# A macaron block on one core: one accumulation per first bank, rest products under a plain If, and reordered engine queues

## The chip, the core and the metric

The kernel runs on one NeuronCore of a Trainium2 chip. Five engines with a queue each work on it: TensorE (PE in the rows; its weight loads are PEld), VectorE (DVE), ScalarE (ACT), GpSimd (POOL) and SyncE (SP, which here only issues DMAs). Each runs its queue in the order of the code; semaphores tie the queues to one another. The metric is the device time in microseconds of one execution.

## The reference

1024 tokens (4 sequences of 256) of width 256 in float32. Two feed-forward blocks with quantized weights (hidden size 704) enclose an attention block that is a gated linear scan:

```python
def qlinear(x, wq, scale):  return x @ ((wq - 128.0) * scale[:, None]).T
def ffn(x):                 return qlinear(silu(qlinear(x, wq_gate, s_gate)) * qlinear(x, wq_up, s_up), wq_down, s_down)
def attn(x):
    gate = sigmoid(x @ Wf.T);  i_in = silu(x @ Wi.T) * (1 - gate)
    o = scan(o_t = gate_t * o_{t-1} + i_in_t);  g = x @ Wg.T
    return (g * rsqrt(mean(g * g) + 1e-5) * g_norm_weight * o * sigmoid(o)) @ Wo.T
x = x + 0.5 * ffn(layernorm(x));  x = x + attn(layernorm(x));  x = x + 0.5 * ffn(layernorm(x))
```

## The kernel before

**Tiles and pairs.** The tokens are 8 tiles of 128, or 4 pairs p of 256 (one sequence each), or 2 groups g of 512. `s` is 0, 1, 2 for the three layer norms, `f` is 0, 1 for the two feed-forwards. For each pair, VectorE takes statistics (`layer_stats`, `layer_variance`), POOL raises to the power -1/2 (`layer_rstd`), VectorE makes `layer_shift`, ACT or VectorE normalises to `xn`, TensorE transposes (`transposes(s, p)`, into `xt_ps`), and the transposed tokens are split in two float32r parts: `xt_hi` (a cast, ACT's `xt_high`) and `xt_lo`, what the cast lost (VectorE's `xt_low`). Every product is made of the high part and then the low part, for accuracy.

**Feed-forward.** The gate and up weights are 11 units m of 128 columns. `gate_up_high` multiplies a unit with xt_hi of a group (2 matmuls of 512 columns), `gate_up_low` with xt_lo (2 more) and then counts `unit_done`. Each two units give one silu (ACT, `silu_gate`) and one product h (VectorE, `h_product`); h too is split, by ACT (`h_high`, for the last half chunk also `tail_copy`) and by POOL or VectorE (`h_lo`; the table H_LO_BY_DVE says which run on VectorE). `down_begin(f, p)` and `down_end(f, p)` are the 8 and 14 matmuls of 256 columns of the second product; `ffn_evac` and `add_ffn` bring it back into x.

**Attention.** `attn_unit(p, j)` is 12 matmuls of 256 columns (j = 0, 1, 2: f, i, g). ACT makes tanh and the forget gate in the bank itself, VectorE `gate_input`, `scan` and `gated_output`, POOL or VectorE the low part a_lo (`gated_lo`), TensorE `mean_square` and `out_pair`.

**Exactness.** The integer weights less 128 are exact in the high part as long as they are small. So a flag is computed on the chip: ACT sums the squares of a weight piece (`check_squares`), POOL takes the maximum (`check(i)`), and TensorE's sequencer loads it (`load_flag`). Only where it is 2^24 or more are the products with the rest of the weights (`weight_rest`) made. With the inputs here the flag is below, so the rest products are branched over.

**Banks.** A unit takes a bank of PSUM, 4 in a ring, and may start (`bank_free`) once the silu or the h that reads the bank's older unit is done. The first six units take the ring and the two `pair_ps` banks. They don't wait for 512 tokens: `early_high(p, m)` and `early_low(p, m)` work on one pair of 256 tokens, one half of the bank each, each half an accumulation of its own. The products of pair 1's low part (12 matmuls) stand in the If on flag 0; the Else redoes all six units with the rest products.

**Order.** What runs when is written out by hand in each engine's list of calls: POOL at lines 387 to 438, ACT 568 to 680, VectorE 885 to 1013, TensorE 1241 to 1369. In the views a line is mostly that of a helper: 1068 early products, 1100 and 1106 high and low unit products, 1155 the second product, 1062 attention, 1040 transposes.

## Time and profile before

| | |
|---|---|
| Median of 3 runs | 107.57 us (106.81 to 107.77) |
| Profiled execution, its own time | 107.38 us |
| Its span in the profile | 105.5 us |
| Busy in the span: PE, DVE, ACT, POOL | 99.6, 81.1, 71.7, 55.1 us |
| Matmuls (PE instructions) | 656 |

The span is what the profile covers; the time has about 2 us around it. A busy TensorE is not one at its peak: matmuls overlap, so what counts is how far apart they start. An idle time shown in brackets behind a row is the engine's wait ahead of it, with what ended it ("issue" is a wait for nothing that the profile shows, such as the sequencer's own work).

### The profile page before, as it was taken

Reading aid. Unit: us, or ns where it says so; the run is one execution under the profiler, and the core shown is the slowest. Engines: PE = TensorE matmul, PEld = TensorE weight load, DVE = VectorE, ACT = ScalarE, POOL = GpSimd, SP = SyncE. Lnnn points to the kernel's source line nnn. Section 1 sums busy time; section 2 is a strip of 40 time slices with the busy share of each in tenths; the row PEclk is TensorE's granted clock in tenths of the full one; section 3 lists DMA queues with packets and bytes.
Section 4 is the critical chain, followed back from the end, with each engine's and each line's share of the span. In section 5 each row is a group of like instructions: output and inputs, shape, how many; then the busy total and the mean of one; then the engine's idle time right before and its main releaser. Section 6 shows DMA issues by size and latency. Waiting matters only on the chain.

```text
span 105.5 us, 1997 instructions
## 1 busy us (share of the span) xinstructions
PE 99.6 (94%) x656; PEld 89.6 (85%) x656; DVE 81.1 (77%) x185; ACT 71.7 (68%) x131; POOL 55.1 (52%) x62
## 2 busy tenths in 40 slices
PE   6989899999999899999999999999999999999970
PEld 6969778777988699999999999888887888889970
DVE  0599799889999976989788998898766538446651
ACT  5099899999664974957777579842889799067000
POOL 3221986853439994054360925705072976945640
PEclk9999999999999999999999999999999999999999
DMA  2999950000000000000000000000000000000155
GB/s 76 270 353 380 370 237 12 0 6 0 3 3 6 0 0 0 6 0 0 0 0 6 0 0 3 0 6 0 3 0 0 6 0 0 0 6 0 49 172 182
DMA packets 3517, 5.69 MB, mean 54 GB/s; under 512 B 432, under 2 KB 2608, under 8 KB 3376
## 3 DMA queue, kind: packets, MB, share of 16 engines
q1 hardware_dynamic: 3504, 5.51, 15.2%
q8 instruction: 9, 0.15, 0.5%
q14 instruction: 4, 0.03, 0.1%
HBM read 4.46 MB, written 1.05 MB: 52 GB/s over the span
## 4 chain that ended last, share of the span: by engine, by line
PE 68%; ACT 9%; DVE 6%; DMA 5%; issue 4%; SPq 3%; POOL 2%; DVEq 0%; ACTq 0%
PE ring L1062 17%; PE pair_ps L1155 14%; PE ring L1100 12%; PE ring L1106 12%; PE pair_ps L1062 7%; DMA w_gu_raw<-w_gu_in 5%; PE xt_ps L1040 5%; ACT hp L507 2%; ACT silu_g L498 2%; ACT xn L475 2%; POOL rstd L354 1%; SPq L268 1%; PE xt_ps L1155 1%; DVE w_o L791 1%; ACT squares L457 1%
## 5 line engine op out<-in xcount | busy, mean ns | idle before, releaser
L361 POOL TENSOR_TENSOR hp<-h,hp 128x512 fp32r<-128x512 f32 x18 | 25.1, 1408 | 14.0 <-ACT hp L507 14.0
L1106 PE MATMUL ring<-xt_lo,w_gu 128*128 128x512 f32 x76 | 24.3, 401 | 0.0
L1100 PE MATMUL ring<-xt_hi,w_gu 128*128 128x512 f32 x76 | 23.8, 394 | 0.1
L1155 PEld LDWEIGHTS pair_ps<-w_dn,hp 128*128 128x128 f32 x165 | 21.0, 191 | 1.3 <-issue 0.8
L1155 PE MATMUL pair_ps<-w_dn,hp 128*128 128x256 f32 x165 | 21.9, 285 | 0.2 <-ACT hp L517 0.2
L749 DVE SCALAR_TENSOR_TENSOR h<-ring,scales,silu_g 128x512 f32<-128x512 f32 (+1 forms) x23 | 17.0, 748 | 5.9 <-ACT silu_g L498 3.9
L498 ACT ACTIVATE silu_g<-ring,scales 128x512 f32<-128x512 f32 (+1 forms) x23 | 15.7, 685 | 6.8 <-PE ring L1106 6.7
L354 POOL TENSOR_TENSOR rstd<-var_eps,neg_half 128x2 f32<-128x2 f32 x12 | 9.0, 750 | 16.8 <-DVE var_eps L702 16.6
L1100 PEld LDWEIGHTS ring<-xt_hi,w_gu 128*128 128x128 f32 x76 | 14.0, 188 | 3.4 <-issue 0.5
L1106 PEld LDWEIGHTS ring<-xt_lo,w_gu 128*128 128x128 f32 x76 | 13.2, 189 | 2.8 <-issue 0.7
L475 ACT ACTIVATE xn<-x,shift,rstd 128x256 f32<-128x256 f32 x20 | 10.9, 595 | 5.5 <-DVE shift L729 5.4
L1062 PE MATMUL ring<-xt_hi,w_at_hi 128*128 128x256 f32 x48 | 14.0, 292 | 0.0
L1062 PE MATMUL ring<-xt_hi,w_at_lo 128*128 128x256 f32 x48 | 13.6, 282 | 0.0
L1062 PE MATMUL ring<-xt_lo,w_at_hi 128*128 128x256 f32 x48 | 13.6, 282 | 0.0
L507 ACT CAST hp<-h 128x512 fp32r<-128x512 f32 x20 | 12.0, 616 | 2.0 <-DVE h L749 1.9
L695 DVE BATCH_NORM_STATS2 stats<-x 128x6 f32<-128x256 f32 x24 | 9.1, 417 | 2.5 <-DMA x<-x_in 2.0
L1062 PEld LDWEIGHTS ring<-xt_hi,w_at_hi 128*128 128x128 f32 x48 | 9.2, 191 | 0.4 <-issue 0.2
L1062 PEld LDWEIGHTS ring<-xt_lo,w_at_hi 128*128 128x128 f32 x48 | 9.2, 191 | 0.0
L1062 PEld LDWEIGHTS ring<-xt_hi,w_at_lo 128*128 128x128 f32 x48 | 9.2, 191 | 0.0
L736 DVE TENSOR_TENSOR xt_lo<-xt_ps,xt_hi 128x512 fp32r<-128x512 f32 x11 | 7.4, 683 | 1.5 <-ACT xt_hi L482 1.5
L482 ACT CAST xt_hi<-xt_ps 128x512 fp32r<-128x512 f32 x11 | 6.4, 582 | 2.0 <-PE xt_ps L1040 1.9
L1040 PE MATMUL xt_ps<-ident,xn 128*128 128x128 f32 x44 | 6.7, 276 | 0.4 <-ACT xn L475 0.4
(86 smaller groups left out, 162.9 us busy)
## 6 DMA issues: line engine op xcount, KB each, us to landing
w_gu_raw<-w_gu_in SPq DMA_DIRECT2D x4, 256.0 KB, 4.1
w_at_raw<-w_attn_in SPq DMA_DIRECT2D x1, 1024.0 KB, 10.3
x<-x_in SPq DMA_DIRECT2D x3, 256.0 KB, 4.1
w_dn_raw<-w_down_in SPq DMA_DIRECT2D x1, 768.0 KB, 7.3
out<-x SPq DMA_DIRECT2D x3, 256.0 KB, 2.3
w_gu_raw<-w_gu_in SPq DMA_DIRECT2D x1, 384.0 KB, 5.5
x<-x_in SPq DMA_DIRECT2D x2, 128.0 KB, 2.1
out<-x SPq DMA_DIRECT2D x2, 128.0 KB, 2.2
```

Source lines behind the costliest of these rows:

```text
L354: pool.tensor_tensor(rstd[:, pair_tiles(p)], var_eps[:, pair_tiles(p)], neg_half[:, :], ALU.pow).then_inc(rstd_ready, 1)
L361: pool.tensor_tensor(hp[:, FULL + c, cols], h32[:, n % SLOTS, :], hp[:, c, cols].bitcast(F32), ALU.subtract).then_inc(h_lo_by_pool, 1)
L475: last = act.activation(xn[:, t, :], x[:, t, :], ACT.Identity, bias=shift[:, t:t + 1], scale=rstd[:, t:t + 1])
L498: act.activation(silu_g[rows(c), n % SLOTS, :], row(bank(u))[src, :], ACT.Silu, scale=scales[src, c:c + 1]).then_inc(silu_ready, 1)
L507: act.copy(hp[:, c, cols], h32[:, n % SLOTS, :]).then_inc(h_hi_ready, 1)
L695: dve.bn_stats(stats[:, t, :], x[:, t, :]).then_inc(stats_done, 1)
L749: dve.scalar_tensor_tensor(out=h32[r, n % SLOTS, :], in0=row(bank(u))[r, :], scalar=scales[r, HC + c:HC + c + 1], in1=silu_g[r, n % SLOTS, :],
L1040: last = pe.transpose(xt_ps[p % 2][:, k, t * P:(t + 1) * P], xn[:, 2 * p + t, k * P:(k + 1) * P], ident[:, :])
L1062: last = pe.matmul(ps, w, v, start=(j == 0), stop=(j == len(parts) - 1))
L1100: pe.matmul(row(bank((f, g, m))), w_gu[:, m, k, :], xt_hi[:, k, cols], start=(k == 0), stop=False)
L1106: last = pe.matmul(row(bank((f, g, m))), w_gu[:, m, k, :], xt_lo[:, k, cols], start=False, stop=(k == KD - 1))
L1155: last = pe.matmul(ps, hp[:, part, cols], w_dn[:, c, :], start=(part == 0), stop=(part == HPARTS - 1))
```

## The change

1. **First banks.** Only the very first product of a bank has the start flag, so both pairs are one accumulation. Of pair 1's 12 low products, six (k = 0) move ahead of flag 0, between the high products; then the flag is loaded, the rest products of all six units stand under an If without Else, and the other six (`early_end`) follow, each closing its unit. `close_begun` and `first_units_again` are gone.
2. **Who does what.** cast(0) moves from ACT to POOL, cast(2) from VectorE to ACT, low(2) from VectorE to POOL, `attn_weights_low(1)` from POOL to VectorE; five more h_lo run on VectorE, among others; the adds of (0, 2) and (1, 0) move to POOL.
3. **Order.** All four lists change. The core:

```diff
-ADD_BY_DVE = ((0, 0), (0, 1), (0, 2), (1, 0))
-H_LO_BY_DVE = (2, 4, 5, 11, 17, 23)
+ADD_BY_DVE = ((0, 0), (0, 1))
+H_LO_BY_DVE = (3, 4, 5, 6, 11, 16, 17, 19, 21, 22, 23)
...
+            def early_step(part, p, m, k):
+                first = part is xt_hi and (p, k) == (0, 0)
+                return pe.matmul(bank((0, 0, m))[:, p, :], w_gu[:, m, k, :], part[:, k, pair_cols(p)], start=first,
+                                 stop=(part is xt_lo and (p, k) == (1, KD - 1)))
...
+            def early_end(m):
+                early_step(xt_lo, 1, m, KD - 1).then_inc(unit_done, 1)
+
+            def rest_of_early(wide_weights):
+                with pe.If(wide_weights >= EXACT_BITS):
+                    for m in range(EARLY):
+                        weight_rest(0, 0, m)
...
             head_bits = load_flag(0)
-            with pe.If(head_bits < EXACT_BITS):
-                early_low(1, 0)
...
-                early_low(1, 5)
-            with pe.Else():
-                first_units_again()
-            gate_up_high(0, 0, 6)
+            rest_of_early(head_bits)
+            early_end(0)
...
+            early_end(5)
             transposes(0, 2)
+            gate_up_high(0, 0, 6)
             gu_bits = load_flag(1)
             gate_up_low(0, 0, 6, gu_bits)
...
-            gate_up_high(0, 1, 4)
+            gate_up(0, 1, 4, gu_bits)
+            gate_up_high(0, 1, 5)
             down_begin(0, 0)
-            gate_up_low(0, 1, 4, gu_bits)
-            gate_up_high(0, 1, 5)
+            gate_up_low(0, 1, 5, gu_bits)
+            gate_up(0, 1, 6, gu_bits)
             dn_bits = load_flag(2)
             down_end(0, 0, dn_bits)
...
-            transposes(1, 0)
             gate_up(0, 1, 9, gu_bits)
             gate_up(0, 1, 10, gu_bits)
+            down(0, 1, dn_bits)
+            down_begin(0, 2)
+            transposes(1, 0)
+            down_end(0, 2, dn_bits)
             attn_unit(0, 0)
             attn_unit(0, 1)
-            down(0, 2, dn_bits)
             attn_unit(0, 2)
             down_begin(0, 3)
             transposes(1, 1)
             down_end(0, 3, dn_bits)
-            attn_unit(1, 1)
             mean_square(0)
             transposes(1, 2)
             attn_unit(1, 0)
+            attn_unit(1, 1)
             attn_unit(1, 2)
```

On POOL, `cast_down(0)` now stands ahead of `layer_rstd(0, 3)` and `low(2)` behind it; `check(2)` stands ahead of the h_lo of group 1. On ACT, `xt_high(0, 2)` stands ahead of `h_high(0, 0, 0)`, `attn_weights_high(0)` ahead of `tail_copy(0, 0)`, and `tanh_of_f(0)` ahead of `normalise(1, 1)`. On VectorE, `scale_w_o` moves from ahead of h_product(0, 1, 1) to behind scan(0) and xt_low(1, 1).

TensorE's queue at the second flag (TENSOR_LOAD), from the end of the first flag's branch on; L1100 and L1114 are unit 6's high half, L1040 the transposes of pair 2. Before:

```order
L1272 UNCONDITIONAL_BRANCH
L1100 MATMUL ring<-xt_hi,w_gu 128x512 x2
L1040 MATMUL xt_ps<-ident,xn 128x128 x4
L1239 TENSOR_LOAD max_sq
L1239 ISA x2
L1122 COMPARE_AND_BRANCH
```

And in the changed kernel, where the L1068 rows are the six closing products:

```order
L1102 UNCONDITIONAL_BRANCH
L1068 MATMUL ring<-xt_lo,w_gu 128x256 x4
L1068 MATMUL pair_ps<-xt_lo,w_gu 128x256 x2
L1040 MATMUL xt_ps<-ident,xn 128x128 x4
L1114 MATMUL ring<-xt_hi,w_gu 128x512 x2
L1239 TENSOR_LOAD max_sq
L1239 ISA x2
L1136 COMPARE_AND_BRANCH
```

The transposes moved from behind unit 6's high half to ahead of it; between that half and the load nothing is left.

TensorE's queue around transposes(1, 0) (L1040). Before, where L1106 is the low half of unit (0, 1, 8), and L1100 and L1106 behind are units (0, 1, 9) and (0, 1, 10):

```order
L1122 UNCONDITIONAL_BRANCH
L1106 MATMUL ring<-xt_lo,w_gu 128x512 x2
L1040 MATMUL xt_ps<-ident,xn 128x128 x4
L1100 MATMUL ring<-xt_hi,w_gu 128x512 x2
L1122 COMPARE_AND_BRANCH
L1117 MATMUL ring<-xt_hi,w_gu_lo 128x512 x2
L1117 MATMUL ring<-xt_lo,w_gu_lo 128x512 x2
L1122 UNCONDITIONAL_BRANCH
L1106 MATMUL ring<-xt_lo,w_gu 128x512 x2
L1100 MATMUL ring<-xt_hi,w_gu 128x512 x2
```

In the changed kernel, where the L1155 rows are down(0, 1), the first eight of down(0, 2), and the rest of it:

```order
L1120 MATMUL ring<-xt_lo,w_gu 128x512 x2
L1155 MATMUL pair_ps<-w_dn,hp 128x256 x10
L1161 COMPARE_AND_BRANCH
L1165 MATMUL pair_ps<-w_dn_lo,hp 128x256 x11
L1161 UNCONDITIONAL_BRANCH
L1155 MATMUL pair_ps<-w_dn,hp 128x256 x11
L1161 COMPARE_AND_BRANCH
L1165 MATMUL pair_ps<-w_dn_lo,hp 128x256 x11
L1161 UNCONDITIONAL_BRANCH
L1155 MATMUL pair_ps<-w_dn,hp 128x256 x9
L1040 MATMUL xt_ps<-ident,xn 128x128 x4
L1155 MATMUL pair_ps<-w_dn,hp 128x256 x2
```

The transposes moved behind the last units, behind down(0, 1) and behind the beginning of down(0, 2).

VectorE's queue in the attention stage of the changed kernel: L820 is gate_input(0), L829 scan(0), L734 xt_low(1, 1), L789 scale_w_o, L806 an eviction, L838 gated_output(0), L796 the rest of the output weights:

```order
L820 SCALAR_TENSOR_TENSOR inp<-ring,inp 128x512
L727 TENSOR_SCALAR shift<-mean_var,rstd 128x1 x2
L829 SCALAR_TENSOR_TENSOR state<-ring,inp 128x256 x2
L734 TENSOR_TENSOR xt_lo<-xt_ps,xt_hi 128x2x256
L789 TENSOR_SCALAR w_o<-w_at_raw,scales 128x256 x2
L806 SCALAR_TENSOR_TENSOR delta<-pair_ps,s_down 128x512
L838 TENSOR_TENSOR state<-ring,inp 128x512
L796 TENSOR_TENSOR w_at_lo<-w_o,w_at_hi 128x512
L693 BN_STATS stats<-x 128x6 x2
```

In the queue of before, scale_w_o stands here instead, behind the first attention weights' rest and ahead of h_product(0, 1, 1) and the eviction of pair 0:

```order
L782 SCALAR_TENSOR_TENSOR w_dn_lo<-w_dn_raw,w_dn 128x768
L798 TENSOR_TENSOR w_at_lo<-w_at_raw,w_at_hi 128x512
L791 TENSOR_SCALAR w_o<-w_at_raw,scales 128x256 x2
L749 SCALAR_TENSOR_TENSOR h<-ring,scales,silu_g 128x512
L808 SCALAR_TENSOR_TENSOR delta<-pair_ps,s_down 128x512
L815 TENSOR_TENSOR x<-x,delta 128x512
```

The two scale_w_o rows moved from the first feed-forward into the attention stage.

## Rows read from the trace of the kernel before

**Rows 1.** The page: busy time by engine, and the granted TensorE clock in 40 slices.

```profile
PE 99.6 (94%) x656; PEld 89.6 (85%) x656; DVE 81.1 (77%) x185; ACT 71.7 (68%) x131; POOL 55.1 (52%) x62
...
PEclk9999999999999999999999999999999999999999
```

**Rows 2.** The chain that ended last: start us, us, what, 10.9 to 14 us.

```profile
10.96 0.27 POOL max_sq L342
11.24 0.68 POOL rstd L354
...
12.32 1.01 ACT xn L475 x2
13.33 0.67 ACT silu_g L498
```

**Rows 3.** TensorE's timeline: start us, us, engine, line, operation, count, [idle before].

```profile
11.27 0.64 PE L1068 MATMUL pair_ps<-xt_hi,w_gu 128*128 128x256 f32 x4
12.29 1.22 PE L1068 MATMUL ring<-xt_lo,w_gu 128*128 128x256 f32 x8 [0.38 <-issue]
...
14.67 0.60 PE L1040 MATMUL xt_ps<-ident,xn 128*128 128x128 f32 x4
15.23 0.73 PE L1106 MATMUL ring<-xt_lo,w_gu 128*128 128x512 f32 x2
```

**Rows 4.** The timeline of weight loading (PEld) at the two flags.

```profile
12.28 0.42 PEld L1068 LDWEIGHTS ring<-xt_lo,w_gu 128*128 128x128 f32 x3 [0.58 <-issue]
...
15.22 0.30 PEld L1106 LDWEIGHTS ring<-xt_lo,w_gu 128*128 128x128 f32 x2 [0.20 <-issue]
```

**Rows 5.** TensorE's timeline at the first unit of the second group.

```profile
20.41 0.73 PE L1106 MATMUL ring<-xt_lo,w_gu 128*128 128x512 f32 x2
```

**Rows 6.** TensorE's timeline at down_end(0, 0).

```profile
25.63 0.63 PE L1100 MATMUL ring<-xt_hi,w_gu 128*128 128x512 f32 x2
26.44 2.07 PE L1155 MATMUL pair_ps<-w_dn,hp 128*128 128x256 f32 x14 [0.19 <-ACT hp L517]
```

**Rows 7.** The same chain, 27 to 40 us.

```profile
27.60 0.97 DVE w_o L791
...
29.25 0.66 DVE h L749
...
36.37 0.46 PE ring L1100 x2
...
37.29 2.95 PE ring L1062 x24
```

**Rows 8.** TensorE's timeline at transposes(1, 0).

```profile
33.73 0.63 PE L1106 MATMUL ring<-xt_lo,w_gu 128*128 128x512 f32 x2
34.78 0.66 PE L1040 MATMUL xt_ps<-ident,xn 128*128 128x128 f32 x4 [0.42 <-ACT xn L475]
```

**Rows 9.** Timelines of VectorE and TensorE in the attention stage.

```profile
46.37 0.69 DVE L736 TENSOR_TENSOR xt_lo<-xt_ps,xt_hi 128x512 fp32r<-128x512 f32 x1 [0.20 <-ACT xt_hi L482]
...
47.36 0.35 PE L1062 MATMUL ring<-xt_hi,w_at_hi 128*128 128x256 f32 x1
...
48.03 1.26 DVE L831 TENSOR_TENSOR_SCAN state<-ring,inp 128x256 f32<-128x256 f32 x2
...
49.61 0.36 PE L1062 MATMUL ring<-xt_hi,w_at_hi 128*128 128x256 f32 x1
...
59.53 0.48 PE L1062 MATMUL pair_ps<-w_at_hi,hp 128*128 128x256 f32 x2
...
66.83 0.47 PE L1062 MATMUL pair_ps<-w_at_hi,hp 128*128 128x256 f32 x2
```

**Rows 10.** Timelines of POOL and VectorE, 12.5 to 15.4 us.

```profile
12.72 1.34 POOL L354 TENSOR_TENSOR rstd<-var_eps,neg_half 128x2 f32<-128x2 f32 x1
...
14.04 1.35 POOL L324 TENSOR_SCALAR w_dn<-w_dn_raw 128x768 fp32r<-128x768 int32 x1
...
12.55 2.15 DVE L769 SCALAR_TENSOR_TENSOR w_gu_lo<-w_gu_raw,w_gu 128x768 fp32r<-128x768 int32 x3
```

More of the change, by code:

```diff
@@ L614, in _ @@
             h_high(0, 1, 5)
+            normalise(1, 0)
             tail_copy(0, 1)
-            attn_weights_high(GATES)
+            xt_high(1, 0)
+            tanh_of_f(0)
+            forget_gate(0)
+            silu_of_i(0)
             normalise(1, 1)
-            silu_of_i(0)
-            tanh_of_f(0)
             square_of_g(0)
-            forget_gate(0)
             xt_high(1, 1)
             normalise(1, 2)
-            silu_of_i(1)
-            silu_of_o(0)
-            xt_high(1, 2)
-            tanh_of_f(1)
-            gated_high(0)
-            forget_gate(1)
+            silu_of_o(0)
+            attn_weights_high(GATES)
+            xt_high(1, 2)
+            gated_high(0)
+            tanh_of_f(1)
+            forget_gate(1)
+            silu_of_i(1)
             square_of_g(1)
@@ L637, in _ @@
             forget_gate(2)
+            xt_high(1, 3)
             square_of_g(2)
+            normalise(2, 0)
             silu_of_o(2)
-            normalise(2, 0)
             tanh_of_f(3)
@@ L894, in _ @@
             normalise(0, 1)
-            cast(2)
+            low(0)
             layer_stats(0, 2)
@@ L936, in _ @@
             layer_stats(1, 1)
[L937 to L938 removed]
             layer_variance(1, 1)
+            layer_stats(1, 2)
             layer_shift(1, 1)
[L941 to L944 removed]
             layer_variance(1, 2)
             gate_input(0)
+            layer_shift(1, 2)
+            scan(0)
             xt_low(1, 1)
[L948 removed]
+            scale_w_o()
```

226 lines of the change are left out of this document (104 added, 122 removed).

## Prediction

> **What bounds the kernel now.** I read the page first: TensorE is busy 94% of the span, at the full granted clock in all 40 slices, and the next engine, VectorE, 77% [rows 1]. So TensorE's own order of work is the bound, and only two things can move the time: the matmuls' number and the holes between them. In the straight line (no Else, no weight rests) the change neither adds nor removes a matmul: the six first units still get 48 matmuls of 256 columns. What is left are the holes. I then went through TensorE's timeline and asked, wherever the next row starts later than the rows before it need (0.23 us for 512 columns, from 0.46 for two; 0.12 for 256, from 2.95 for 24 [rows 7]), what released it. The holes that matter lie ahead of 68 us. In order:
>
> (a) The first flag. The check on POOL ends at 10.96 + 0.27 = 11.23 us [rows 2]; the first matmul behind the flag starts at 12.29 after 0.38 us of idle [rows 3], its weight load after 0.58 [rows 4]. So load, compare and branch take about 1.05 us from the check's end. The 12 closing matmuls are out by 13.8, but unit 6 starts only near 14.1: its bank waits for the first silu, which ACT ran at 13.33 to 14.00 behind normalise(0, 2) (12.32 to 13.33), and this behind rstd(0, 2), which follows the check on POOL [rows 2]. Then comes the second flag's load: unit 6's low half waits until 15.23, with 0.20 us of idle weight loading in front [rows 3, 4].
> (b) The low half of unit (0, 1, 0), at 20.41, waits for xt_lo(0, 3) and loses only about 0.1: its row lasts 0.73 us where that of 25.63, of the same two matmuls, lasts 0.63 [rows 5, 6].
> (c) down_end(0, 0) starts at 26.44 on ACT's tail_copy: 0.81 us after the two matmuls of 25.63, which need 0.46. About 0.35 is lost [rows 6].
> (d) transposes(1, 0) waits for ACT's xn: TensorE stands still 0.42 by the row, and 0.59 is lost against a dense line (33.73 + 0.46 = 34.19, and the row begins at 34.78) [rows 8]. The chain before it goes through VectorE's scale_w_o (27.60 until the next step's 29.25), which holds up all behind it there [rows 7].
> (e) attn(1, 1) at 47.36 comes 0.3 after the end of its xt_lo (46.37 + 0.69) and loses 0.2; (f) out_pair(1) at 59.53 and (g) out_pair(2) at 66.83, both on POOL's a_lo, lose 0.2 each [rows 9].
>
> **The change, part by part.**
> *First banks.* One start flag per bank, and six closing matmuls (k = 0 of pair 1) stand ahead of the flag: 6 x 0.12 = 0.72 us of work that can run while the flag is loaded. In before, TensorE was through at 11.27 + 0.64 = 11.91 [rows 3]; now it has work until about 12.5, past 12.29. The hole at the flag (0.4 to 0.5) closes, and the other six closers are done near 13.3 in place of 13.8. But the next step doesn't get earlier: silu(0, 0, 0) still starts at 13.33, since the check, rstd(0, 2) and normalise(0, 2) follow the same weight piece in the same order. transposes(0, 2) now fills that pause (xn lands at 13.33) instead of standing behind unit 6, where it took 15.23 - 14.67 with the wait, 0.45 without [rows 3]. But it was also the cover of the second flag's load. If the sequencer takes that load up only once unit 6 is through its silu wait (about 14.1), 1.05 us later is 15.15, against 15.23. The load's bounds are nothing (its check was through by 12.72, when POOL began the next row [rows 10]) and 1.05 us. I take the upper, as the only figure here that times a load from a known start: 0.1 for all of (a), with 0 and 0.55 as its ends.
>
> The Trainium skill (Runtime: NRT & Kernel Launch, Instruction fetch mechanics) puts a register load at about 200 ns per register. By that, (a) would give about 0.5, and the sum below would be 1.85. The row's 1.05 us speaks against it, though it holds a compare and a branch too.
>
> *(b).* low(2) leaves VectorE for POOL, and one of the two xt_lo goes ahead of two h products; ahead of the second still stand, from rstd(0, 3) on, one shift, three h products, the other xt_lo and low(3), about 4.4 us. It is needed at about 20.0, so rstd(0, 3) must end by 15.6. On POOL that rstd now stands behind cast_down(0), which can begin between 12.7 (POOL is free) and 14.0 (its DMA had landed by then) and took 1.35; rstd takes 0.68 to 1.34 [rows 2, 10]. So it ends between 14.8 and 16.7. The ends are +0.1 and -0.8; I take half of the hole, 0.05, since the middle (15.7) is about what is needed.
>
> *(c).* down_end(0, 0) moves behind the low half of unit (0, 1, 5) and the whole of (0, 1, 6): three halves, 1.4 us more cover. On ACT one more cast of 512 columns comes ahead of tail_copy, no longer than a silu's 0.67 [rows 2]. 1.4 - 0.67 is more than 0.35. I take 0.35, with 0 as the lower end.
>
> *(d).* Units (0, 1, 9) and (0, 1, 10) (1.85 us) and down_begin(0, 2) (0.95) now stand ahead of transposes(1, 0), and scale_w_o (1.65) is out of its chain. 2.8 us of cover against a hole of 0.59: I take 0.55. This is the surest term.
>
> *(e) to (g).* Behind transposes(1, 1), mean_square(0) and transposes(1, 2) now run before the unit that needs it, 0.8 us against 0.22: I take 0.2. For (f) the cover is the same as before, and for (g) mean_square(2) moves ahead of transposes(2, 0): half of the two, 0.2.
>
> *Edits at nothing.* cast(0) and the first squares change places between POOL and ACT; what that may hold up ahead of the flag, the silu wait at 14.1 swallows. The h_lo that move from POOL to VectorE, and the adds that move back, lie behind a dense TensorE; if that cover went, each would cost about an xt_lo's 0.69 us once [rows 9]. The branch now jumps over 24 matmuls in place of 60.
>
> Sum: 0.1 + 0.05 + 0.35 + 0.55 + 0.2 + 0.2 = 1.45. Against the profiled execution (107.38, of which the span is 105.5) that is 105.9. The median of the runs shown is 107.57, 0.19 above it, so 106.1 against the median.
>
> **The rivals.**
> *A short load.* The second flag costs nothing, all of (a) is won: 0.45 more, 105.7. For it: its check is long through. Against it: 0.20 us of idle in front of the very load in before, with twice the cover.
>
> *The attention stage gives it back.* VectorE gets scale_w_o (1.65) there, and ACT's attn_weights_high(GATES) now waits for scale_w_o, with xt_high(1, 2) queued behind it. Step by step I have xt_lo(1, 2) about 0.3 us ahead of attn(2, 1), which needs it. If that fails by a little, (e) to (g) and 0.5 more are lost: 107.0.
>
> *Slower.* The same place, but VectorE as late against TensorE as before. There scan(0) ran 48.03 to 49.29, and attn(1, 0), which takes its bank, began at 49.61 [rows 9]. In the new order xt_low(1, 1), scale_w_o, an eviction, gated_output, a weight rest, stats and variance stand between scan(0) and the end of xt_low(1, 2): about 0.65 + 1.65 + 0.6 + 0.6 + 0.6 + 0.7 + 0.4 = 5.2 us, an estimate from an xt_lo row's 0.69 less what rows overlap [rows 9] for each 512-column step. TensorE has two units (2.9 us by 24 in 2.95 [rows 7]) between the one that needs scan(0) and the one that needs xt_lo(1, 2). So it would stand still 2.3 us, and 3 if POOL slows scale_w_o: 108.4 to 109.1. It decides as soon as scan(0) ends less than 2.3 us ahead of the unit that takes its bank. Against it: tanh_of_f(0) no longer stands behind normalise(1, 1) on ACT, so scan(0) should end more than 3 us ahead.
>
> *A shared port.* POOL's rstd took 1.34 us while VectorE made three weight rests (12.55 to 14.70 [rows 10]), and 0.68 before [rows 2]. low(2) on POOL now meets VectorE's low(3) and h products, and cast_down(0) and rstd(0, 3) meet low(4). If all run at their slow figures, (b) turns to -0.8 and (c) is lost: 107.3, that is, no change. The Trainium skill states such a rule (Advanced Engine Details and Errata, VectorE Performance Modes): VectorE's second SBUF port is shared with GpSimd, and their instructions block each other. The trace agrees by the 1.34 against 0.68.
>
> **How the numbers follow.** Forecast (106.1, own range 105.5 to 106.8) 0.50; short load (105.7) 0.10; attention stage (107.0) 0.18; shared port (107.3) 0.12; slower (108.4 to 109.1) 0.10. The range 105.1 to 107.6 leaves out the slower case and little else. A measurement of this kernel tells about 1% from no change, that is below 106.5 or above 108.6. Faster takes most of the forecast (0.41), the short load (0.10) and a little of the third case (0.03): 0.54; slower 0.08; the rest, 0.38, is within 1%.
>
> **What would show it.** Right: no idle in front of the first closer behind the flag (near 12.5 us); transposes(0, 2) near 13.4 and unit 6 near 14.1; its low half not before 15.0, with idle weight loading ahead of it; transposes(1, 0) near 36 without a wait; the first unit of the second feed-forward near 67 in place of 68.3, and the same distance from there to the end. Wrong: unit 6's low half at 14.6 (short load); a wait of ACT for scale_w_o of over 1 us with TensorE idle at attn(2, 1) (slower); unit (0, 1, 0)'s low half after 20.4 (shared port); or any hole over 0.4 us that I did not name.

## The result and the profile after

The changed kernel takes **106.94 us** (median of 20 runs, 106.54 to 107.42) against 107.47 us of the kernel before, measured beside it: a ratio of **0.9958** (0.9939 to 0.9978). A second measurement of the same two gave 0.993 (0.9903 to 0.9956). So the change won 0.5 to 0.8 us, where I had forecast 1.45. The time of 106.94 lies inside the range, outside the forecast's own range (105.5 to 106.8), and within the 1% that the prediction counted as no change; the second median, 106.69, lies just inside the forecast's own range. Every ratio in this document leaves out executions over 1.5% above the fastest of their kernel, which were two of six and two of seven in experiment 9 and none elsewhere.

The page of the changed kernel, busy time by engine:

```profile
PE 99.4 (95%) x656; PEld 90.7 (86%) x656; DVE 84.6 (81%) x187; ACT 71.8 (68%) x131; POOL 51.0 (49%) x61
```

The share of TensorE hardly moved [rows 1]; the holes changed places. The first place is the start. TensorE's timeline of the changed kernel at the two flags (compare [rows 3]):

```profile
13.23 0.64 PE L1068 MATMUL ring<-xt_lo,w_gu 128*128 128x256 f32 x4
...
13.95 0.60 PE L1040 MATMUL xt_ps<-ident,xn 128*128 128x128 f32 x4
14.44 0.70 PE L1114 MATMUL ring<-xt_hi,w_gu 128*128 128x512 f32 x2
15.40 0.73 PE L1120 MATMUL ring<-xt_lo,w_gu 128*128 128x512 f32 x2 [0.25 <-issue]
```

No idle stands before the first closer behind the flag (13.23), the transposes fill the wait for the first silu (13.95), and the second flag's load, which lost its cover, leaves a hole: the two matmuls of 14.44 need 0.46 us, the next start at 15.40, so 0.50 is lost (experiments 9 and 11 move the load and close it). Unit 6's low half comes 0.17 us later than in [rows 3].

The second place is the end of the first feed-forward. The chain that ended last, from there to the second feed-forward (start us, us, what; compare [rows 7]):

```profile
35.31 0.63 ACT tail_hi L510
35.95 1.10 DVE hp L757
37.09 1.65 DVE w_at_lo L796
...
40.31 4.54 PE ring L1062 x36
...
48.76 5.76 PE ring L1062 x48
```

From 33 to 40 us the chain leaves TensorE and runs mostly through VectorE. From 40.31 on it is TensorE alone, until the first unit of the second feed-forward (68.26). TensorE's timeline in that stretch (compare [rows 8]):

```profile
32.91 3.75 PE L1155 MATMUL pair_ps<-w_dn,hp 128*128 128x256 f32 x30
37.10 0.66 PE L1040 MATMUL xt_ps<-ident,xn 128*128 128x128 f32 x4 [0.43 <-ACT xn L473]
37.83 1.99 PE L1155 MATMUL pair_ps<-w_dn,hp 128*128 128x256 f32 x14
```

Thirty matmuls of 256 columns at 0.12 us from 32.91 end near 36.5: 0.6 us of hole before transposes(1, 0). The transposes need 0.45, so 0.28 is lost before down_end(0, 2), and its 14 matmuls end near 39.5 while the first attention unit starts at 40.31: 0.8 more. That is **1.7 us of holes** in three places, where I had forecast none and before had 0.59.

The first of the three waits for ACT's xn(1, 0). ACT's timeline, first before, then the changed kernel:

```profile
33.63 1.09 ACT L475 ACTIVATE xn<-x,shift,rstd 128x256 f32<-128x256 f32 x2 [1.44 <-DVE shift L729]
```

```profile
35.95 1.09 ACT L473 ACTIVATE xn<-x,shift,rstd 128x256 f32<-128x256 f32 x2
```

TensorE comes to the transposes 2.32 us later than before (36.51 against 34.19), but xn comes 2.32 us later too, so the hole is 0.59 as before. The change had moved this chain back in two queues: on VectorE, layer_shift(1, 0) went from ahead of h_product(0, 1, 3) to behind h_product(0, 1, 5); on ACT, normalise(1, 0) went from ahead of h_high(0, 1, 2) to behind h_high(0, 1, 5).

The rows on the two engines behind those holes (VectorE and POOL, changed kernel):

```profile
31.22 2.58 POOL L361 TENSOR_TENSOR hp<-h,hp 128x512 fp32r<-128x512 f32 x2 [1.13 <-ACT hp L505]
...
32.70 1.13 DVE L700 TENSOR_SCALAR var_eps<-mean_var 128x2 f32<-128x2 f32 x1
...
35.21 1.30 POOL L361 TENSOR_TENSOR hp<-h,hp 128x512 fp32r<-128x512 f32 x1 [0.60 <-ACT hp L505]
...
35.95 1.10 DVE L757 TENSOR_TENSOR hp<-h,tail_hi 64x512 fp32r<-64x512 f32 x1 [0.32 <-ACT tail_hi L510]
...
36.46 1.73 POOL L349 TENSOR_TENSOR w_at_lo<-w_at_raw,w_at_hi 128x512 fp32r<-128x512 f32 x1
...
37.09 1.65 DVE L796 TENSOR_TENSOR w_at_lo<-w_at_raw,w_at_hi 128x512 fp32r<-128x512 f32 x1
```

Read the ends, not the starts. VectorE's 32.70 is a step on two numbers a partition; it ends at 33.83, just after POOL's two rows (31.22 + 2.58 = 33.80). VectorE's 35.95 can go only when POOL's 35.21 is over (36.51); 0.54 later it ends (37.05). POOL's 36.46 has waited for it and ends 1.14 after (38.19). VectorE's 37.09 has waited for that and ends 0.55 after (38.74). The two engines seem to take turns, and the recorded lengths hold the waits for each other: none of them is shown as idle time. This gave **theory S**: VectorE's steps on SBUF (the on-chip memory) and POOL's block each other here, and the change, which splits the attention weights' rests over both engines (one on each, side by side), makes them meet on the chain. Its rival, **theory Q**: VectorE's and ACT's queues are simply in an unlucky order there, with too much ahead of xn(1, 0) and xt_low(1, 0).

### The profile page after: what moved, and what is told of

Same layout as the page of the kernel before. It is cut to its first block, busy times and chain, and to the rows that moved or that the text cites. A ratio compares the mean times of both kernels' runs of the same rounds, so it can differ in the third digit from the quotient of the medians.

```text
span 105.1 us, 1997 instructions
## 1 busy us (share of the span) xinstructions
PE 99.4 (95%) x656; PEld 90.7 (86%) x656; DVE 84.6 (81%) x187; ACT 71.8 (68%) x131; POOL 51.0 (49%) x61
## 3 DMA queue, kind: packets, MB, share of 16 engines
HBM read 4.46 MB, written 1.05 MB: 52 GB/s over the span
## 4 chain that ended last, share of the span: by engine, by line
PE 89%; DVE 6%; issue 2%; ACT 1%; DVEq 0%
PE ring L1120 17%; PE ring L1114 17%; PE ring L1062 17%; PE pair_ps L1155 14%; PE pair_ps L1062 7%; PE pair_ps L1020 5%; PE xt_ps L1040 4%; PE ring L1068 4%; PE pair_ps L1068 2%; DVE w_at_lo L796 2%; DVE h L747 1%; PE xt_ps L1155 1%; DVE hp L757 1%; PE xt_ps L1030 1%; DVE delta L806 1%
## 5 line engine op out<-in xcount | busy, mean ns | idle before, releaser
L361 POOL TENSOR_TENSOR hp<-h,hp 128x512 fp32r<-128x512 f32 x13 | 17.7, 1371 | 12.4 <-ACT hp L505 12.4
L1114 PE MATMUL ring<-xt_hi,w_gu 128*128 128x512 f32 x76 | 23.7, 393 | 0.0
L1155 PE MATMUL pair_ps<-w_dn,hp 128*128 128x256 f32 x165 | 21.5, 284 | 0.1
L1155 PEld LDWEIGHTS pair_ps<-w_dn,hp 128*128 128x128 f32 x165 | 20.8, 191 | 0.9 <-issue 0.5
L1114 PEld LDWEIGHTS ring<-xt_hi,w_gu 128*128 128x128 f32 x76 | 14.1, 188 | 3.0
L354 POOL TENSOR_TENSOR rstd<-var_eps,neg_half 128x2 f32<-128x2 f32 x12 | 8.4, 698 | 16.2 <-DVE var_eps L700 15.9
L473 ACT ACTIVATE xn<-x,shift,rstd 128x256 f32<-128x256 f32 x20 | 10.9, 596 | 0.8 <-DVE shift L727 0.7
L367 POOL TENSOR_TENSOR x<-x,delta 128x512 f32<-128x512 f32 x5 | 6.5, 1293 | 9.9 <-DVE delta L806 9.9
L734 DVE TENSOR_TENSOR xt_lo<-xt_ps,xt_hi 128x512 fp32r<-128x512 f32 x11 | 7.5, 686 | 1.9 <-ACT xt_hi L480 1.8
```

The costliest lines, as they stand in the source:

```text
L354: pool.tensor_tensor(rstd[:, pair_tiles(p)], var_eps[:, pair_tiles(p)], neg_half[:, :], ALU.pow).then_inc(rstd_ready, 1)
L361: pool.tensor_tensor(hp[:, FULL + c, cols], h32[:, n % SLOTS, :], hp[:, c, cols].bitcast(F32), ALU.subtract).then_inc(h_lo_by_pool, 1)
L473: last = act.activation(xn[:, t, :], x[:, t, :], ACT.Identity, bias=shift[:, t:t + 1], scale=rstd[:, t:t + 1])
L734: dve.tensor_tensor(xt_lo[:, :, pair_cols(p)], xt_ps[p % 2][:, :, :], xt_hi[:, :, pair_cols(p)].bitcast(F32), ALU.subtract).then_inc(xt_lo ...
L1114: pe.matmul(row(bank((f, g, m))), w_gu[:, m, k, :], xt_hi[:, k, cols], start=(k == 0), stop=False)
L1155: last = pe.matmul(ps, hp[:, part, cols], w_dn[:, c, :], start=(part == 0), stop=(part == HPARTS - 1))
```

## The experiments

Times are medians. Each ratio is against the kernel before, run beside it.

**1. All rests of the attention weights on VectorE.** One more 128x512 step on the engine that is late:

```
-AT_LO_BY_DVE = (0, 1, 3)
+AT_LO_BY_DVE = (0, 1, 2, 3)
 (POOL)     h_lo(0, 1, 4)
-           attn_weights_low(2)
 (VectorE)  attn_weights_low(1)
+           attn_weights_low(2)
```

> The changed kernel, with the third attention weight's rest (attn_weights_low(2)) moved from POOL to VectorE, right behind attn_weights_low(1): VectorE gets one 128x512 step more ahead of xt_low(1, 0), POOL one less. Theory S (the two engines take turns at a shared port): in after VectorE's h_lo(0, 1, 5) took 1.10 and attn_weights_low(1) 1.65 us beside POOL's rows at 35.21 and 36.46, against 0.68 alone; without POOL's row both of VectorE's steps take about 0.7 and end near 38.4 in place of 38.74, although they are two; xt_low(1, 0) and attn(0, 0) come 0.1 to 0.4 us sooner (attn(0, 0) near 40.0). Theory Q (VectorE's queue is simply too long there): the extra step costs its 0.6 to 0.7 us, attn(0, 0) comes near 40.9, the time rises by about as much as is not absorbed later, 0.3 to 0.6 us: near 107.4.

Measured: **106.10 us**, ratio 0.9881 (0.9853 to 0.9908). Its timeline on VectorE and TensorE:

```profile
36.88 1.29 DVE L795 TENSOR_TENSOR w_at_lo<-w_at_raw,w_at_hi 128x512 fp32r<-128x512 f32 x2
38.20 0.69 DVE L805 SCALAR_TENSOR_TENSOR delta<-pair_ps,s_down 128x512 f32<-128x512 f32 x1
38.81 0.68 DVE L733 TENSOR_TENSOR xt_lo<-xt_ps,xt_hi 128x512 fp32r<-128x512 f32 x1
...
36.88 0.66 PE L1040 MATMUL xt_ps<-ident,xn 128*128 128x128 f32 x4 [0.43 <-ACT xn L472]
37.61 1.99 PE L1155 MATMUL pair_ps<-w_dn,hp 128*128 128x256 f32 x14
39.59 0.36 PE L1062 MATMUL ring<-xt_hi,w_at_hi 128*128 128x256 f32 x1
```

Two steps take 1.29 us where one had taken 1.65, and xt_low(1, 0) follows at 38.81 in place of 39.38. From unit 6's low half to the first attention unit it is 39.59 - 15.18 = 24.41 us, against 40.31 - 15.40 = 24.91. More work on the late engine made it earlier: S, and against Q as the cause of the third hole, which shrank from 0.8 to 0.3 us. The first two holes, 0.59 ahead of 36.88 and 0.28 ahead of 37.61, are what they were.

**2. Both on POOL**, the reverse: attn_weights_low(1) goes back to POOL, ahead of attn_weights_low(2).

```
-AT_LO_BY_DVE = (0, 1, 3)
+AT_LO_BY_DVE = (0, 3)
 (POOL)     h_lo(0, 1, 4)
+           attn_weights_low(1)
            attn_weights_low(2)
```

> The changed kernel with attn_weights_low(1) put back on POOL, ahead of attn_weights_low(2), as in before: both on one engine again, this time on the slower one. Theory S: it is the splitting of the two over engines that take turns at one port which costs; with both on POOL VectorE has xt_lo(1, 0) ready near 39.1 and POOL ends the second rest between 39.0 and 39.8, so attn(0, 0) starts near 39.5 to 39.8 (40.31 in the changed kernel) and the time falls to 106.2 to 106.6. Rival (POOL is the slow engine for this work, 1.73 us a piece as in the changed kernel): the two end at 36.46 + 2 x 1.73 = 39.9, attn(0, 0) starts near 40.1, and the time stays at 106.7 to 107.0.

Measured: 106.17 us, ratio 0.9874 (0.9848 to 0.99). POOL's, VectorE's and TensorE's timeline:

```profile
36.76 2.98 POOL L349 TENSOR_TENSOR w_at_lo<-w_at_raw,w_at_hi 128x512 fp32r<-128x512 f32 x2
...
38.70 0.69 DVE L735 TENSOR_TENSOR xt_lo<-xt_ps,xt_hi 128x512 fp32r<-128x512 f32 x1 [0.62 <-ACT xt_hi L481]
...
39.95 0.28 PE L1062 MATMUL ring<-xt_hi,w_at_hi 128*128 128x256 f32 x1
```

VectorE now idles before xt_low, and the first attention unit stands 39.95 - 15.68 = 24.27 us behind unit 6's low half. Both on one engine, whichever, is 0.5 to 0.8 us better (against the changed kernel's two medians, 106.94 and 106.69) than one on each. The splitting cost that much. Here too the first two holes stay (transposes(1, 0) at 37.38, 0.43 us of idle for xn in front), and only the third closes.

**3. The normalise chain first**, the edit by theory Q:

```
 (VectorE)  h_product(0, 1, 4)
+           layer_shift(1, 0)
            h_product(0, 1, 5)
-           layer_shift(1, 0)
 (ACT)      h_high(0, 1, 4)
+           normalise(1, 0)
            h_high(0, 1, 5)
-           normalise(1, 0)
```

> The changed kernel with the normalise chain of pair (1, 0) moved ahead: on VectorE its shift goes ahead of h_product(0, 1, 5), on ACT its normalise goes ahead of the cast of h (0, 1, 5). Theory Q (queue order): xn is there 0.8 us sooner (near 36.2 in place of 37.04), transposes(1, 0) starts without a wait near 36.5, down_end(0, 2) near 37.5 and attn(0, 0) 0.3 to 0.6 us sooner; time 106.4 to 106.7. Theory S (shared port): the first hole (0.61) closes, but xt_low(1, 0) still stands behind VectorE's steps that POOL blocks, so attn(0, 0) stays within 0.15 us of 40.31 counted from the same first unit, and the time within 0.15 us of the changed kernel's 106.94.

Measured: 107.03 us, ratio 0.9964 (0.9947 to 0.9982): as the changed kernel. Its timeline:

```profile
36.30 0.60 PE L1040 MATMUL xt_ps<-ident,xn 128*128 128x128 f32 x4
38.18 1.99 PE L1155 MATMUL pair_ps<-w_dn,hp 128*128 128x256 f32 x14 [1.28 <-DVE hp L757]
...
36.60 1.48 DVE L757 TENSOR_TENSOR hp<-h,tail_hi 64x512 fp32r<-64x512 f32 x1 [1.03 <-ACT tail_hi L510]
```

The wait for xn is gone, and the next one is as long: VectorE's h_lo(0, 1, 5), now later, falls on POOL's attn_weights_low(2) (36.26, 1.27 us long) and takes 1.48 in place of the 0.69 that it takes in experiment 4, without that row. Each theory had a part: the hole at transposes(1, 0) did close by order alone, at 36.30, as Q said; the time stayed, as S said, though the first attention unit, counted from the first unit, came 0.27 us later, outside the 0.15 that S allowed. So the order of the queues makes the wait for xn, but to move xn ahead only moves the loss.

**4. Experiments 1 and 3 together**, and one step more:

```
 (VectorE)
+xt_low(1, 0)
 ffn_evac(0, 1)
-xt_low(1, 0)
```

> The run with all attention weight rests on VectorE, plus the normalise chain of pair (1, 0) ahead as in the run with xn first, plus xt_low(1, 0) ahead of ffn_evac(0, 1) on VectorE. Alone, xn first moved the hole from transposes(1, 0) to down_end(0, 2), which waited 1.28 us for VectorE's h_lo(0, 1, 5), itself 1.48 us long beside two POOL rows. Theory S (shared port): only POOL's h_lo(0, 1, 4) is left to meet that step (it ends near 36.3), so h_lo(0, 1, 5) ends near 36.9 to 37.2 and down_end(0, 2) starts near 37.2; xt_lo(1, 0) ends near 39.0, at which attn(0, 0) starts: of the 1.18 us of holes at these three places 0.5 to 0.7 goes, and the time falls from 106.1 to 105.4 to 105.7. Theory Q (queue order alone): as xn first won nothing by itself, nothing more is won here either, 106.0 to 106.3.

Measured: 106.20 us, ratio 0.9875 (0.9846 to 0.9903). This fell as Q said, and my 105.4 to 105.7 was wrong. No POOL row blocks VectorE's h_lo(0, 1, 5) any more; it is simply late:

```profile
36.79 0.69 DVE L756 TENSOR_TENSOR hp<-h,tail_hi 64x512 fp32r<-64x512 f32 x1 [1.03 <-ACT tail_hi L509]
...
37.58 1.99 PE L1155 MATMUL pair_ps<-w_dn,hp 128*128 128x256 f32 x14 [0.48 <-DVE hp L756]
```

With normalise ahead, ACT has tail_hi ready only near 36.8, and down_end(0, 2) waits for the rest of it. So once this meeting is gone, ACT's queue does decide: xn first and tail first cost about the same. One meeting is left in every run of the changed queues: VectorE's var_eps(1, 0), held by POOL's h_lo, takes 1.13 to 1.15 us (0.17 before), and the h products stand behind it. No run takes it away, so its share of the 1 us or so that is still lost here is open.

**5. The first-bank part alone**, on the kernel before, all queues as they were:

```
+ early_low(1, 0) ... early_low(1, 5)      (k = 0 only)
  head_bits = load_flag(0)
- with pe.If(...): six closers   with pe.Else(): first_units_again()
+ rest_of_early(head_bits)
+ early_end(0) ... early_end(5)
```

> The kernel before with the first-bank part of the change alone (one accumulation over both pairs, rest products under an If without Else, six closing products ahead of the flag); all other queues as before, so the first transposes of pair 2 stay behind the high half of unit 6. My theory, by term (a) of the prediction: the hole at the first flag (0.5 us) closes, but unit 6 still starts only when the first silu has run (14.13 us in before), so its low half stays near 15.2 and the time falls by 0 to 0.15 us: 107.3 to 107.5. Rival: the whole of what the changed kernel gains up to unit 6's low half counted from its first unit (8.34 us in before, 7.75 in after, that is 0.59) comes from the flag: low half near 14.7, time near 106.9.

Measured: 107.08 us against 107.34, ratio 0.997 (0.9946 to 0.9994). TensorE's timeline:

```profile
14.14 0.70 PE L1114 MATMUL ring<-xt_hi,w_gu 128*128 128x512 f32 x2 [0.34 <-ACT silu_g L498]
...
15.22 0.73 PE L1120 MATMUL ring<-xt_lo,w_gu 128*128 128x512 f32 x2
```

The hole at the flag is closed, and unit 6 waits for the silu: 14.14 and 15.22, against 14.13 and 15.23 before. The profile stands on my theory's side; the 0.26 us lies a little over its bound, with an interval that holds 0.06 to 0.58.

**6. The queues alone**: the changed kernel with two accumulations per bank and the If with its Else, as before. Run twice, the second time beside the changed kernel.

```
-early_low(1, 0) ... early_low(1, 5)       (k = 0 only)
 head_bits = load_flag(0)
-rest_of_early(head_bits)
-early_end(0) ... early_end(5)
+with pe.If(head_bits < EXACT_BITS): early_low(1, 0) ... early_low(1, 5)
+with pe.Else(): first_units_again()
 transposes(0, 2)
```

> The changed kernel with the first-bank part undone: two accumulations per bank, the twelve closing products under the If, the Else as in before; all queues as in the changed kernel. By the run with the flag alone that part is worth 0.26 us (0.997, 0.9946 to 0.9994). If the two parts add, this run lies between: 107.1 to 107.3, with a hole of 0.3 to 0.6 us at the first flag and unit 6 later by as much, for transposes(0, 2) and unit 6 now wait for the closers alone. If the queues are bound further on (transposes(1, 0) by ACT's xn) the flag's loss is taken up by a shorter wait there, and the time stays within 0.1 us of 106.94.

> The changed kernel without its first-bank part, once more, beside the changed kernel: 106.4 to 106.6 if the part costs 0.4 to 0.6 us, 106.8 to 107.0 if it costs nothing. A mechanism for a cost: with all six first closers ahead of the flag and all six second ones behind it, the first unit is complete only after seven of the twelve closers, in place of two, so the first silu, which frees unit 6's bank, starts no sooner although the hole at the flag is gone; by this alone the cost is 0 to 0.1 us.

> The changed kernel, unchanged, on the same chip as the run without its first-bank part. If that part costs nothing beside the new queues, both have the same time within 0.15 us; if it costs what the two earlier ratios say (0.9958 against 0.9901), this one is 0.4 to 0.6 us slower.

Measured: 106.48 us, ratio 0.9901 (0.988 to 0.9922); then 106.55, ratio 0.9917 (0.9889 to 0.9945), beside 106.69, ratio 0.993 (0.9903 to 0.9956), of the changed kernel. The first run missed both of its expectations and seemed to say that the first-bank part costs 0.5 us; on one chip it is 0.14, within the intervals. Beside the new queues the part is worth nothing that can be measured, in either direction.

**7. Before, once more**, for a second profile of its start.

> The kernel before, unchanged, for a second profile of its start. In the first one the first weight piece landed at 5.43 us and the first unit started at 6.89; in the profiles of the other kernels, whose loads are issued at the same times, the piece landed between 5.38 and 6.21 and the first unit started between 6.96 and 7.65. If the landing simply differs from execution to execution, the first unit starts later here, between 7.0 and 7.6, a hole at the first flag is shorter by as much, and unit 6 still starts near 14.1 (the slack ahead of the flag takes it up). If the change of order on ACT and POOL is what delays the start, it is at 6.9 again.

Measured: 107.58 us. TensorE's timeline (its first unit, the first closer, unit 6; compare [rows 3]):

```profile
7.37 1.23 PE L1068 MATMUL ring<-xt_hi,w_gu 128*128 128x256 f32 x8 [0.28 <-issue]
...
12.23 1.12 PE L1068 MATMUL ring<-xt_lo,w_gu 128*128 128x256 f32 x8
...
13.84 0.70 PE L1100 MATMUL ring<-xt_hi,w_gu 128*128 128x512 f32 x2
```

The start was 0.48 us later than in the first profile, the hole at the flag is gone (from 11.27 on the matmuls run dense through the twelve closers), and unit 6 is no later. So the hole of [rows 3] was not lost time: it was slack in which a late start disappears. The changed kernel has less of it: its first unit started at 7.65, and its first silu waited 0.20 us for TensorE; in experiment 1, with the first unit at 7.45, unit 6 started at 14.22 in place of 14.44. So some 0.2 us of a late start reach unit 6 there.

**8. xt_high ahead of the squares on ACT** (the changed kernel's start).

```
 (ACT)
-check_squares(0)
 xt_high_first(0)
 xt_high_first(1)
+check_squares(0)
```

> The changed kernel with ACT's first two xt_high ahead of the squares of piece 0, as POOL's cast of that piece no longer needs ACT. In after the first unit started at 7.65 us, 0.76 later than in before, behind xt_high at 6.93, which stood behind the squares (6.21 to 6.93), which waited for a weight piece that landed at 6.20 (5.43 in before). If the order on ACT costs it: xt_high at 6.3, the first unit near 7.0 and the time 0.2 to 0.6 us lower, as far as the later first flag does not give it back (the squares end 0.7 later, and check, flag and the second load with them). If the landing of the piece is what differs from run to run: the first unit follows the cast of the piece, and the time stays within 0.2 us of 106.94.

Measured: 107.25 us, ratio 0.9993 (0.9975 to 1.0011): 0.3 slower than the changed kernel by the medians, though both profiled executions took 106.9. TensorE's timeline:

```profile
6.96 0.71 PE L1068 MATMUL ring<-xt_hi,w_gu 128*128 128x256 f32 x4 [0.30 <-ACT xt_hi L485]
8.14 0.74 PE L1068 MATMUL ring<-xt_hi,w_gu 128*128 128x256 f32 x4 [0.47 <-ACT w_gu L461]
```

The first unit is earlier by 0.7, and the third waits for the next piece's cast, which now stands further back. Neither expectation held: the order on ACT does move the start, but into a new wait, and unit 6's low half stays at 15.38.

**9. The second flag's load first**, ahead of transposes(0, 2), and VectorE's low(1) and low(4) out of the way of POOL's check.

```
 (TensorE)
+gu_bits = load_flag(1)
 transposes(0, 2)
 gate_up_high(0, 0, 6)
-gu_bits = load_flag(1)
 (VectorE)
-low(1)
-low(4)
 layer_variance(0, 3)
+low(1)
 ...
 xt_low(0, 3)
+low(4)
```

> The changed kernel with the second flag's load ahead of transposes(0, 2), and VectorE's weight rests low(1) and low(4) moved out of the way of POOL's check of all squares (behind the next variance, and behind xt_low(0, 3)). Theory of the prediction's term (a): the load costs 0.50 us ahead of unit 6's low half since the sequencer takes it up only when the wait for the first silu is over. With the load ahead of that wait, unit 6's low half follows its high half without a hole (0.46 us behind it), near 14.8 to 14.9 in place of 15.40. Theory S adds: the check took 1.30 us beside two rests on VectorE; without them it takes 0.3 and ends near 12.7. What is won there, 0.4 to 0.5 us, goes on to the hole at transposes(1, 0) only so far as VectorE and ACT are sooner too: time 106.4 to 106.8. Rival (the chain on VectorE, ACT and POOL ahead of transposes(1, 0) doesn't follow TensorE's pace): transposes(1, 0) stays at 37.1 less the first unit's shift, and the time within 0.15 us of 106.94.

Measured: 106.73 us (the median of all six executions), ratio 0.9911 (0.9879 to 0.9943, of the four that count). The six spread from 106.11 to 108.47. In the profiled one (106.21 us) unit 6's low half starts at 14.68, 0.54 behind the high half: the hole is gone. With the edits of experiment 4 added:

> The edits of the run with all rests on VectorE, xn first and xt_low(1, 0) ahead, and those of the second flag together. If the two stretches are independent (14 to 16 us and 36 to 40 us), their gains against 106.94 add: 1.2 to 1.5 from the later stretch and 0.2 to 0.5 from the earlier, 105.0 to 105.5. If the later stretch is bound by a chain that does not follow TensorE's pace, the earlier gain becomes a longer wait there, and the time equals that of the later edits alone, within 0.15 us.

Measured: 105.62 us (of all seven executions, from 105.24 to 107.86), ratio 0.9815 (0.9792 to 0.9838, of the five that count). This time the profiled one took 107.86; the granted clock was 1.0 in both profiles. The two profiles, first that of 106.21, then that of 107.86, at the same place on VectorE, POOL and TensorE:

```profile
16.27 1.10 DVE L767 SCALAR_TENSOR_TENSOR w_gu_lo<-w_gu_raw,w_gu 128x768 fp32r<-128x768 int32 x1
...
16.51 4.98 POOL L361 TENSOR_TENSOR hp<-h,hp 128x512 fp32r<-128x512 f32 x3
```

```profile
16.39 1.29 POOL L361 TENSOR_TENSOR hp<-h,hp 128x512 fp32r<-128x512 f32 x1
...
16.43 2.07 DVE L766 SCALAR_TENSOR_TENSOR w_gu_lo<-w_gu_raw,w_gu 128x768 fp32r<-128x768 int32 x1
...
19.97 0.69 PE L1114 MATMUL ring<-xt_hi,w_gu 128*128 128x512 f32 x2 [0.38 <-DVE h L746]
```

(The two kernels differ only behind 30 us.) Where VectorE's rest is first by 0.24 us, it takes 1.10 and POOL waits, which nobody needs. Where POOL is first by 0.04, VectorE's rest takes 2.07, the h product behind it is late, and TensorE stands still ahead of 19.97 and twice more by 22.6. That this race makes the spread is a guess from one pair of profiles; the next run was made for it.

**10. Without that meeting**: experiments 1 and 9, and h_lo(0, 0, 0) moved from POOL to VectorE.

```
 (POOL)     low(2)
-           h_lo(0, 0, 0)
 (VectorE)  xt_low(0, 3)
+           h_lo(0, 0, 0)
            low(4)
```

> All attention weight rests on VectorE and all the second flag's edits, and h_lo(0, 0, 0) moved from POOL to VectorE, behind xt_low(0, 3). Theory S: the spread in the two runs with the second flag's edits is a race for the shared port near 16.4 us: in the disturbed execution POOL's h_lo(0, 0, 0) began at 16.39, 0.04 us ahead of VectorE's low(3), which then took 2.07 us in place of 1.10, and the h products behind it came 0.8 to 1.1 us late and left TensorE 1.2 us of holes at 19 to 22 us. Without that POOL row low(3) takes 1.0 to 1.3 in every execution, the times lie within 0.6 us of each other, none over 107, median 105.5 to 105.9. Rival (the spread is the run's, not this meeting's): again one execution in three is 2 us over the others.

Measured: **108.33 us** (108.17 to 108.54), ratio 1.0086 (1.0067 to 1.0105). The spread is gone, as expected, and the time is wrong by 2.5 us. The step at 16.27 takes 0.95 now, but other meetings take its place, on VectorE and POOL:

```profile
18.29 3.00 POOL L361 TENSOR_TENSOR hp<-h,hp 128x512 fp32r<-128x512 f32 x2 [1.95 <-ACT hp L503]
...
20.07 1.78 DVE L765 SCALAR_TENSOR_TENSOR w_gu_lo<-w_gu_raw,w_gu 128x512 fp32r<-128x512 int32 x1
...
28.14 1.29 POOL L361 TENSOR_TENSOR hp<-h,hp 128x512 fp32r<-128x512 f32 x1 [1.82 <-ACT hp L503]
...
28.16 2.09 DVE L778 SCALAR_TENSOR_TENSOR w_dn_lo<-w_dn_raw,w_dn 128x768 fp32r<-128x768 int32 x1
```

The rests that take 0.69 and 0.95 us alone take 1.78 and 2.09, the second behind a POOL row that began 0.02 us sooner; the six times, 0.4 us apart, fit that it goes so each time. Behind the first TensorE stands still 1.4 us, behind the second transposes(1, 0) comes 1.5 late. I had moved one step to be rid of one meeting and made two. As the time rose by more than the spread had been, this run does not show that the race made the spread.

**11. The best version**: all rests on VectorE (1), and of experiment 9 the load's place alone; then the same without the first-bank part.

```
-AT_LO_BY_DVE = (0, 1, 3)
+AT_LO_BY_DVE = (0, 1, 2, 3)               (attn_weights_low(2) as in experiment 1)
+gu_bits = load_flag(1)
 transposes(0, 2)
 gate_up_high(0, 0, 6)
-gu_bits = load_flag(1)
```

> The run with all attention weight rests on VectorE, and of the second flag's edits only the load's place: ahead of transposes(0, 2), VectorE's order untouched. Theory: the check of all squares still runs beside two weight rests on VectorE and ends near 13.0 to 13.7; the load then ends near 14.0 to 14.5, unit 6 starts at 14.2 to 14.6 and its low half follows without a hole at 14.7 to 15.1 in place of 15.2 to 15.4. VectorE's low(3) keeps its place behind xt_low(0, 2) and its weight rests ahead, so the spread of 2 us that the run with the second flag's three edits showed (106.1 to 108.5) should not be there; time 105.7 to 106.1. Rival: the spread comes from the load itself; then it is here too, with times over 107.5.

> The changed kernel with all attention weight rests on VectorE and the second flag's load ahead of transposes(0, 2), once more, beside the same edits without the first-bank part: 105.6 to 105.9, as before.

> The changed kernel without its first-bank part, with all attention weight rests on VectorE and the second flag's load ahead of transposes(0, 2). If the first-bank part costs 0.4 us or more beside the new queues, this is faster than the same edits with that part by as much: 105.2 to 105.4; if it costs nothing, 105.7 to 105.9, with a hole of about 0.5 us at the first flag.

Measured: **105.78 us**, ratio 0.9839 (0.9816 to 0.9862), and again 105.66, ratio 0.9845 (0.9803 to 0.9888): about 1.6% under before, and faster than the changed kernel by 1.0 to 1.2 us. Without the first-bank part 105.68, ratio 0.984 (0.9802 to 0.9878): the same. The spread of experiment 9 is not there (105.44 to 105.91 in the first, 105.25 to 106.33 in the second), so it did not come from the load; what is left, by elimination, are the steps moved on VectorE. TensorE's timeline in the first of the three:

```profile
14.14 0.63 PE L1040 MATMUL xt_ps<-ident,xn 128*128 128x128 f32 x4 [0.43 <-issue]
14.52 0.70 PE L1114 MATMUL ring<-xt_hi,w_gu 128*128 128x512 f32 x2
15.06 0.63 PE L1120 MATMUL ring<-xt_lo,w_gu 128*128 128x512 f32 x2
```

The load now stands ahead of the transposes and leaves its idle there (in the second run none is seen there either), and the hole behind unit 6's high half is gone. The 0.3 to 0.4 us against experiment 1 is what the load's place was worth.

## Why the prediction was wrong, point by point

*Start.* Not in my sum. The first unit came 0.76 us later than in before's profile, as the engines could take up the first weight piece only at 6.20 in place of 5.43. In the other profiles, with the same loads, that was between 5.37 and 6.28. Some 0.2 us of it reached unit 6 (experiment 7).

*(a), 0.1 us: the waits as described, the gain not seen.* The hole at the flag closed, the silu still decided, and the low half of unit 6 started after 15.0, with idle loading ahead of it: 0.96 us behind the start of the high half, near my upper bound of 1.05. But it started at 15.40, not 15.15, and at 15.22 with the part alone, against 15.23 before. That part was worth 0.26 us in time (0.06 to 0.58), and nothing beside the new queues. The first closer came at 13.23, not near 12.5, since TensorE had started later. The rival of a short load is out: the load cost 0.50 us.

*(b), 0.05, and (c), 0.35: right.* Unit (0, 1, 0)'s low half lost 0.07 us, and down_end(0, 0) started at 27.51 without a wait. That low half started at 20.53, so by the letter my sign of the shared port (after 20.4) was met; but it started at 20.41 before, so the sign could tell nothing.

*(d), 0.55: the step that failed*, and I had called it the surest term. I set 2.8 us of new cover on TensorE against a hole of 0.59, as if the chain to xn(1, 0) kept its place and only lost scale_w_o. TensorE did come later by what the terms say (34.19 + 2.8 - 0.5 = 36.5; my "near 36" was a slip). But the change had moved xn's chain back in the queues of VectorE and ACT, by 2.3 us, and I had not followed it: the hole stayed at 0.59. I also asked only whether transposes(1, 0) had cover, not whether down_end(0, 2) and the attention unit had, which now stand right behind it: they lost 0.28 and 0.8. So 1.7 us of holes stand where I had none. Two causes are seen. The splitting of the attention weights' rests made 0.5 to 0.7 of the 0.8 us, and 0.5 to 0.8 us of the time (experiments 1 and 2): attn_weights_low(1), new on VectorE beside attn_weights_low(2) on POOL, took 1.65 us in place of 0.69. In my sum that move had no term; of the other moves between the two engines I had written that they "lie behind a dense TensorE", and without that cover would each cost about 0.69 us, a step of its own length. TensorE was not dense there, and the cost was the other engine's step. The order of the queues makes the wait for xn: with normalise ahead, that hole closes (experiment 3). But nothing tried here brings the last 1 us or so of the three holes back (experiment 4), and what would is open.

*The shared port rival* (107.3) had the mechanism and came nearer to the time than the forecast, and I looked for it at the wrong place: at (b) and (c), which did not lose. I gave it 0.12. The Trainium skill (SBUF — State Buffer, SBUF: two separate sides) states it as a lock: the pair of ports that VectorE and GpSimd share is held for a whole instruction, also by a VectorE instruction with two SBUF inputs when the GpSimd instruction reads SBUF, and whoever starts first has it. By that rule blocked steps of one form on VectorE end the same time behind the end of POOL's row. The traces agree: 0.54 us behind at 37.05, 0.55 at 38.74, and 0.55 at 38.08 in experiment 3. VectorE's evictions, which read PSUM, fit as well: they take 0.69 us beside POOL's row (37.38 in experiment 2) and without one (38.20 in experiment 1).

*(e) to (g), 0.4: about right in sum, not one by one.* In the chain 48 matmuls run from 48.76 without a break (48 x 0.12 = 5.76), so (e) is won. At (f), where I had seen no new cover, the 0.2 is won in full; at (g), where I had seen some, 0.13 us stands ahead of out_pair(2) in both profiles. Taking half of the two was lucky. The rival of the attention stage and the slower case did not come: there is no step of VectorE or ACT on the chain from 40.31 to the second feed-forward.

*Together.* Transposes(1, 1), ahead of which TensorE has done the same work in both kernels, and the first unit of the second feed-forward, first before and then in the changed kernel:

```profile
45.12 0.60 PE L1040 MATMUL xt_ps<-ident,xn 128*128 128x128 f32 x4
...
68.34 0.63 PE L1100 MATMUL ring<-xt_hi,w_gu 128*128 128x512 f32 x2
```

```profile
45.65 0.60 PE L1040 MATMUL xt_ps<-ident,xn 128*128 128x128 f32 x4
...
68.26 0.63 PE L1114 MATMUL ring<-xt_hi,w_gu 128*128 128x512 f32 x2
```

| TensorE, us | forecast | changed kernel | experiment 1 |
|---|---|---|---|
| unit 6's low half to transposes(1, 1) | 0.95 won | 0.36 lost | 0.13 won |
| from there to the second feed-forward | 0.4 won | 0.61 won | 0.76 won |
| from there to the last matmul | 0 | 0.22 won | 0.18 won |

So the second feed-forward began at 68.26, not near 67, and part of what was won came where I had forecast nothing. Experiments 1 and 2 land on the forecast's 106.1 (106.10 and 106.17), but by luck: the first feed-forward is still 0.8 us short of the forecast in experiment 1, and the later stages make up much of it. What won the 0.2 us behind 68 us was not tested.

## What to carry to other kernels

Work moved ahead of a wait is cover only if the chain that ends the wait stays where it was: follow that chain through every queue that the change reorders, and then ask what waits next. A step moved between VectorE and POOL must be costed by what runs on the other engine at that moment, not by its own length alone; here two halves of one job on the two engines side by side were slower than both on either. In these profiles such waits show only as long rows: compare a row with the shortest of its form, and its end with the other engine's. And before a hole is booked as a gain, ask what it absorbs: a hole ahead of a wait that another chain ends is slack for what is late before it.
